# Projection reordered, one expert's layernorm moved later, and a block closed by semaphores

### What does this kernel compute?

```python
qkv = (x @ Wqkv + bqkv).reshape(B, L, 3, n_heads, head_dim)
scores = jnp.einsum('bqhd,bkhd->bhqk', q, k) / math.sqrt(head_dim)
scores = scores + slopes[None, :, None, None] * bias[None, None]      # -|i - j| * slope
probs = jax.nn.softmax(scores, axis=-1)
out = jnp.einsum('bhqk,bkhd->bqhd', probs, v).reshape(B, L, D) @ Wout + bout
...
logits = jnp.einsum('bsh,eh->bse', x, router_w) + router_b            # top 2 of 8, cap 512
h = jax.nn.relu(jnp.einsum('ceh,ehi->cei', inputs, experts_inter))
out = jnp.einsum('cei,eih->ceh', h, experts_out) * in_w[..., None]
combined = jnp.zeros_like(x_flat).at[used_idx].add(out.reshape(-1, hidden))
...
x = _layernorm(x + attention(x)); x = _layernorm(x + moe(x))
```

### What does the change do?

- Projection: the four query/key blocks and four value tiles of a chunk alternate; the turning of the next chunk comes before the norms' product. Waits that were preset by semaphore increments at the start are left out for the first chunk. ScalarE's exponentials for the near blocks, the turned rows' scaling and the first item's loads are spread over the chunks in pieces. The biases of queries, keys and output are loaded as 6 rows and turned by TensorE; Wqkv is loaded in two parts. The second item's stack loads go to the attention's SyncE stream, and the wait for the last stores of the parts to before item 16.
- Experts: the sixth expert's late layernorm (statistics, root, scale, rows) is done in one piece after the seventh's relu and the last rows of the sums; the groups of rows whose roots are taken together end at 2, 5 and 8 chunks.
- The expert block is made with `no_gpsimd_drain=True`.

```diff
         def _(sp):
+            sp.dma_start(w[:, :, 0:2 * D], wqkv[:, 0:2 * D].rearrange("(k p) n -> p k n", p=P)).then_inc(w_in, 16)
+            sp.dma_start(bias_rows[0:QK_BIASES, :], bqkv[0:2 * D].rearrange("(m p) -> m p", p=P)).then_inc(bias_in, 16)
+            sp.dma_start(bias_rows[QK_BIASES:BIASES, :], bout.rearrange("(m p) -> m p", p=P)).then_inc(bias_in, 16)
             sp.dma_start(nslope[:, :], slopes).then_inc(slopes_in, 16)
-            sp.dma_start(w[:, :, 0:3 * D], wqkv.rearrange("(k p) n -> p k n", p=P)).then_inc(w_in, 16)
-            sp.dma_start(bcol[:, :], bqkv[0:2 * D].rearrange("(m p) -> p m", p=P),
-                         allow_slow_non_contiguous=True).then_inc(bcol_in, 16)
...
-                if n == SHIFT_AT + 2:
-                    for m in range(4):
-                        sp.wait_ge(parts_out[m], 16 * (QG + 1))
-                    sp.wait_ge(turn_out, 32)
-                    b, h = ITEMS[1]
-                    load_stacks(sp, t, parts_dram, q_pos, k_pos, h, b, 1, ROW_POS)
-                    load_shift_rows(sp, t, shift_dram, h, b, 1)
-            for m in range(4):
-                sp.wait_ge(parts_out[m], 16 * (NCH + 1))
             sp.wait_ge(blank_out, 48)
...
-            for n in range(NCH):
-                i, par = divmod(n, 2)
-                qk(i, par)
...
-                v_product(i, par, 0)
-                if n < NCH - 1:
-                    v_product(i, par, 1)
-                if 0 < n < NCH - 1:
-                    transposes(i + par, 1 - par)
...
-                norms(i, par)
+            for n in range(1, NCH - 1):
+                for m in range(4):
+                    qk(n, m)
+                    values(n, m)
+                transposes(n + 1)
+                norms(n)
...
+            for n in range(1, NCH - 1):
+                top_norm_of(n - 1, 0)
+                take_rest(n, 0)
+                add_v(n, 0)
+                top_norm_of(n - 1, 1)
+                shift_steps(n, 0)
+                take_rest(n, 1)
+                lo(n, 0)
+                add_v(n, 1)
...
             for n, (b, h) in enumerate(ITEMS):
-                if n < 2:
+                if n < 1:
                     continue
                 k = n % STACKS
                 if (b, h) == ITEMS[H]:
                     sp.wait_ge(t["shift_out"], 32)
+                    for m in range(4):
+                        sp.wait_ge(t["parts_out"][m], 16 * NCH)
...
-        GROUP_ENDS = (0, 3, 6, NCH)
+        GROUP_ENDS = (0, 2, 5, NCH)
...
-        with nc.Block() as block:
+        with nc.Block(no_gpsimd_drain=True) as block:
...
-                    if e >= LATE:
-                        if e == EX - 1:
-                            for n in range(GROUP_ENDS[2], NCH):
-                                normalise(n)
-                        for s in range(ST):
-                            late_root(e, s)
-                            late_normalise(e, s)
-                            if e == LATE and s == 0:
-                                root(0)
-                            if e == LATE and s < GROUP_ENDS[1]:
-                                normalise(s)
+                    if e == LATE:
+                        root(0)
+                        normalise(0)
+                        normalise(1)
+                        root(1)
+                        normalise(2)
+                normalise(6)
+                normalise(7)
+                late_root(LATE, 0, ST)
+                for s in range(ST):
+                    late_normalise(LATE, s)
+                for s in range(ST):
+                    late_root(EX - 1, s, s + 1)
+                    late_normalise(EX - 1, s)
...
+                def second_late():
+                    late_statistics(LATE, 0, ST)
+                    late_scales(LATE, 0, ST)
+                    wait_for_late(EX - 1)
+                    for s in range(ST):
+                        add_late(EX - 1, s)
+                        late_statistics(EX - 1, s, s + 1)
+                        late_scales(EX - 1, s, s + 1)
```

More of the change, by code:

```diff
@@ L240, in load_k_stack, with load_k_piece @@
+def load_k_piece(sp, t, parts_dram, k_pos, h, b, k, piece):
     k_st, stack_in = t["k_stack"][k], t["stack_in"][k]
     head = slice(h, h + 1) if isinstance(h, int) else bass.ds(h, 1)
[L242 to L248, removed]
@@ L253, in load_stacks @@
 def load_stacks(sp, t, parts_dram, q_pos, k_pos, h, b, k, q_row):
-    load_q_stack(sp, t, parts_dram, q_pos, h, b, k, q_row)
-    load_k_stack(sp, t, parts_dram, k_pos, h, b, k)
+    for piece in range(Q_PIECES):
+        load_q_piece(sp, t, parts_dram, q_pos, h, b, k, q_row, piece)
+    for piece in range(K_PIECES):
+        load_k_piece(sp, t, parts_dram, k_pos, h, b, k, piece)
 def load_shift_rows(sp, t, shift_dram, h, b, k):
@@ L277, in widen_shift @@
     dve.wait_ge(step, at + 4)
[L278 to L281, removed]
+def widen_shift(dve, t, b, part):
+    dve.tensor_tensor(t["shift_wide"][:, b, part, :], t["shift_zeros"][:, :],
+                      t["shift_parts"][:, part, b:b + 1].broadcast_to([H, CH]), ALU.add).then_inc(t["shift_done"], 1)
 def load_route_weights(sp, t, bout, router_b):
@@ L314, in project_phase @@
         w_outT = sb("w_outT", [P, 2, D], F32)
+        bias_rows = sb("bias_rows", [BIASES, P], F32)
         b_col = sb("b_out_columns", [P, 2], F32)
         b_wide = sb("b_out_wide", [P, 2, P], F32)
-        bcol = sb("bias_qk_columns", [P, 4], F32)
+        bcol = sb("bias_qk_columns", [P, QK_BIASES], F32)
         bv = sb("bias_v_rows", [P, DX], F32)
-        split = [sb(f"split{m}", [P, 3, CH], BF16) for m in range(4)]
         rest = [sb(f"rest{m}", [P, CH], F32) for m in range(4)]
-        w_in = sem("w_in")
-        bcol_in = sem("bias_qk_columns_in")
+        square = [sb(f"square{m}", [P, CH], BF16) for m in range(4)]
+        heads_of = sb("heads_of_rows", [P, 2, H], BF16)
+        norm_max = sb("norm_max", [H, 2, NCH], F32)
+        top_norm = sb("top_norm", [H, 2, B], F32)
+        bound = sb("bound", [H, B], F32)
+        worst = sb("worst", [H, 1], F32)
+        okay = sb("okay", [1, 1], F32)
+        product = sb("norm_product", [H, B], F32)
+        blank = sb("blank", [P, ST, ROW], F32)
+        turn = [sb(f"turn{half}", [TURN_HEADS * POS, L], BF16) for half in range(2)]
+        split, parts_out = t["split"], t["parts_out"]
+        shift, shift_w, zeros = t["shift"], t["shift_wide"], t["shift_zeros"]
+        shift_done, shift_out = t["shift_done"], t["shift_out"]
+        dist, nslope, near = t["distance"], t["minus_slopes"], t["near_bias"]
+        w_in = sem("w_qk_in")
+        w_v_in = sem("w_v_in")
+        bias_in = sem("bias_rows_in")
+        bias_T = sem("bias_rows_turned")
         bv_in = sem("bias_v_rows_in")
@@ L396, in _, with store_parts @@
[L396 to L401, removed]
+            def store_parts(n, m):
+                sp.wait_ge(lo_done, n * 4 + m + 1)
+                sp.dma_start(parts_dram[m // 2, :, (m % 2) * 8:(m % 2) * 8 + 8, :, n * CH:(n + 1) * CH]
+                             .rearrange("p h d n -> (h d) p n"), split[m][:, :, :]).then_inc(parts_out[m], 16)
@@ new lines, in _ @@
+                if n == 0:
+                    sp.wait_ge(blank_done, 1)
+                    for rows, width in ((z_dram, ROW), (acc_dram, D), (weights_dram, E)):
+                        sp.dma_start(rows[NT:NT + ST, :, :].rearrange("t p n -> p t n"), blank[:, :, 0:width])\
+                          .then_inc(blank_out, 16)
+                    load_route_weights(sp, t, bout, router_b)
+                if n == TURN_CHUNK - 2:
+                    for half in range(2):
+                        heads = slice(half * TURN_HEADS, (half + 1) * TURN_HEADS)
+                        sp.dma_start(turn[half][:, :], k_pos[heads, LEFT, 3:, :]).then_inc(turn_in, 16)
@@ L410, in _ @@
+                if n == TURN_CHUNK:
+                    sp.wait_ge(turn_done, TURN_PIECES)
+                    for half in range(2):
                         sp.dma_start(t["turn_rows"][half * TURN_HEADS:(half + 1) * TURN_HEADS, :, :]
                                      .rearrange("h r n -> (h r) n"), turn[half][:, :]).then_inc(turn_out, 16)
-                if n == SHIFT_AT + 1:
-                    sp.wait_ge(shift_done, 1)
+                if n == SHIFT_CHUNK:
+                    sp.wait_ge(shift_done, 3)
@@ L455, in v_product, with qk @@
[L455 to L461, removed]
+            def qk(n, m):
+                if m == 0:
+                    pe.wait_ge(xT_a, n + 1)
+                    pe.wait_ge(xT_v, n + 1)
+                if n >= 1:
+                    pe.wait_ge(rest_done, (n - 1) * 4 + m + 1)
+                    if m >= 2:
+                        pe.wait_ge(n_done, (n - 1) * 2 + m - 1)
+                for k in range(2):
+                    mm = pe.matmul(ps[:, 2 + m, :], w[:, k, m * P:(m + 1) * P], xT[n % 2][:, k, :],
+                                   start=(k == 0), stop=(k == 1))
```

(246 more changed lines are left out.)

335 lines of the change are left out of this document (141 added, 194 removed).

### What did one profiled run look like?

One profiled execution on the slowest core, in us unless ns is written; L12 is line 12 of the kernel. 1 busy time (PEld: TensorE's weight loads), 2 busy tenths in 40 slices (PEclk: granted clock), 3 DMA queues, 4 the chain that ended last, 5 costly groups with the idle time before them and its releaser, 6 DMA issues. The chain is left out here.

```text
span 1148.9 us, 35288 instructions
## 1 busy us (share of the span) xinstructions
PE 1050.4 (91%) x15369; PEld 659.8 (57%) x15369; DVE 441.9 (38%) x1020; ACT 826.2 (72%) x833; POOL 305.0 (27%) x454
## 2 busy tenths in 40 slices
PE   6888799999999999999899999999969289999984
PEld 3444365665675655576555756746548246666644
DVE  3666614533432422225234623324336711111262
ACT  3453399999999999999799999999945264111153
POOL 3222111222121111112221521211311155555522
PEclk9999899999999999999899999999989589999997
DMA  7354412223112111112322121210216246444742
GB/s 221 120 174 148 147 38 62 62 68 75 55 53 65 49 40 44 41 43 78 116 69 59 46 76 48 61 50 15 79 22 244 54 125 181 112 111 111 223 161 92
DMA packets 77022, 104.51 MB, mean 91 GB/s; under 512 B 14520, under 2 KB 63040, under 8 KB 76864
## 3 DMA queue, kind: packets, MB, share of 16 engines
q1 hardware_dynamic: 66224, 87.94, 24.9%
q0 software_dynamic: 6080, 9.06, 3.8%
q10 hardware_dynamic: 4560, 5.19, 1.6%
HBM read 66.49 MB, written 31.48 MB: 85 GB/s over the span
## 5 line engine op out<-in xcount | busy, mean ns | idle before, releaser
L907 ACT ACTIVATE prob<-ps 128x1536 f32<-128x1536 f32 (+4 forms) x504 | 667.0, 1466 | 39.4 <-PE ps L863 37.9
L863 PE MATMUL ps<-q_stack,k_stack 111*32 111x512 bf16 (+17 forms) x6848 | 430.1, 311 | 17.5 <-ACT prob L907 8.6
L887 PE MATMUL ps<-prob,v_head 128*32 128x128 f32 (+7 forms) x7228 | 430.9, 341 | 0.0
L863 PEld LDWEIGHTS ps<-q_stack,k_stack 111*32 111x32 bf16 (+5 forms) x6848 | 215.6, 97 | 204.7 <-ACT prob L907 114.7
L887 PEld LDWEIGHTS ps<-prob,v_head 128*32 128x32 f32 x7228 | 243.4, 110 | 78.5 <-issue 17.6
L918 POOL TENSOR_TENSOR prob<-prob,near_bias 128x128 f32<-128x128 f32 x256 | 125.6, 495 | 550.5 <-ACT prob L907 550.2
L918 DVE TENSOR_TENSOR prob<-prob,near_bias 128x128 f32<-128x128 f32 x256 | 86.3, 344 | 447.7 <-ACT prob L907 447.6
L936 DVE RECIPROCAL o_rec<-o_den 128x128 f32<-128x128 f32 x128 | 112.9, 922 | 0.6
L1599 PE MATMUL ps<-xeT,w 128*128 128x512 f32 x224 | 100.8, 608 | 5.1 <-ACT hT L1677 4.4
L1613 PE MATMUL ps<-w,hT 128*128 128x256 f32 x448 | 97.9, 379 | 0.0
L1677 ACT ACTIVATE hT<-ps 128x512 f32<-128x512 f32 x28 | 16.7, 596 | 109.6 <-PE ps L1599 109.6
(11 more groups left out here) (162 smaller groups left out, 577.8 us busy)
## 6 DMA issues: line engine op xcount, KB each, us to landing
qk_parts<-split SPq DMA_DIRECT2D x32, 384.0 KB, 2.9
w<-L_ffn_experts_inter_dram SPq DMA_DIRECT2D x7, 1024.0 KB, 6.4
w<-n_L_ffn_experts_out_dram SPq DMA_DIRECT2D x7, 1024.0 KB, 9.9
q_stack<-qk_parts SPq DMA_DIRECT2D x31, 192.0 KB
k_stack<-qk_parts SPq DMA_DIRECT2D x31, 192.0 KB
z_rows<-v SPq DMA_DIRECT2D x8, 516.0 KB, 3.4
xin<-in_L_attn_x_dram ACTq DMA_DIRECT2D x8, 512.0 KB, 3.7
heads<-o_out SPq DMA_DIRECT2D x128, 32.0 KB, 2.4
```

The source lines that it names most:

```text
L863: mm = pe.matmul(ps[k:k + keys, SLOT_BANKS * (c % 2) + bank, col:col + z - a], k_st[n % STACKS][0:rows, kb * P + k:kb * P + k + keys], q_s ...
L887: mm = pe.matmul(ps[32 * g:32 * g + 32, 6 + n % 2, column:column + width * times], vh[n % 2][:, kb, :], moving, start=g not in begun, stop ...
L907: act.activation(prob[:, c % RING, 0:at + z - a], ps[:, bank:bank + SLOT_BANKS, :].rearrange("p c n -> p (c n)")[:, 0:at + z - a], ACT.Exp ...
```

### What were the times without the change?

| what | value |
|---|---|
| median of 3 runs | 1151.32 us (1146.88 to 1151.95) |
| profiled execution, its time | 1150.59 us |
| its span | 1148.9 us |
| mean granted TensorE clock | 0.966 |
| TensorE matmul busy | 1050.4 us, 91% |
| ScalarE busy | 826.2 us, 72% |
| VectorE busy | 441.9 us, 38% |
| GpSimd busy | 305.0 us, 27% |
| first instruction of attention's TensorE stream | at 138.29 us |

### What was expected?

The prediction took TensorE to set the projection's pace without being kept full. It summed 1151.3 - 15 (projection) - 6 (experts) - 2 (closing without the drain) = 1128 us, and said 1129 us, range 1120 to 1139.

### Did it help?

The kernel now needs 2.9% less time.

The changed kernel takes 1116.32 us (median of 4 runs, 1115.72 to 1117.33) beside 1151.41 us of the kernel before in the same runs. The ratio is 0.9705, with a 95% interval of 0.968 to 0.973: faster by 2.95%, some 34 us (35 us by the medians), where 22 us had been forecast. The span of the profiled execution fell from 1148.9 to 1114.3 us, by 34.6 us.

A forecast was written before the change was run, and what follows sets the result against it.

The forecast's parts named there:

- 9 us from the value wait: Projection: of the 10.3 us in seven chunks that the value product waits for VectorE to empty two banks, 9 us go.
- What the order does: Projection: one value tile behind each query/key block gives VectorE time to empty a bank; the 9 us rest on this.
- I charge nothing: Second item's loads, moved behind the first item: its score work hides them, so they were put at no cost.
- 1.5 us more: Projection's end: it no longer waits for its last stores, a gain of 1.5 us.
- Start and chunk 0: Projection: biases as rows and a split weight load start the first product 3.5 us sooner; 1 us more inside chunk 0.
- The seventh expert: Expert block: later layernorm removes TensorE's 4.41 us wait and some 1.6 us of lowered clock; last stores move along: 6 us.
- Closing without the drain may give 2 us: End of the expert block: the span ends 7.6 us after the last store's issue; leaving out the drain may give 2 us.
- The other side: Projection: finer interleaving makes in-order engines wait at every block, 2 us per chunk; with expert gain lost, 1165 us; slower 0.02.

### Why was the prediction right in direction and wrong in size?

The forecast was 1129 us (1120 to 1139); 1116.3 us were measured. The forecast added up 23 us: 15 us in the projection, 6 us in the experts and 2 us at the end. The span fell by 34.6 us: 20.8 us before the first score, 6.0 us in the seventh expert, 5.8 us behind the last store, and 2 us elsewhere. The steps that failed are terms of that sum. The wait for the value banks was put at 9 us, and chunks 1 to 6 gave 13.1 us; closing without the drain was put at 2 us and gave 5.8 us; start and chunk 0 were put at 4.5 us and gave 5.8 us. These make up 9 of the 11.6 us that the sum missed. One step was wrong in kind: the moved loads were put at nothing and the last stores at 1.5 us, each by itself, while the two put back together cost 8.6 us.

The main cause of the measured gain is the projection, and there the order: TensorE no longer waits for VectorE in its chunks. It could keep that gain whole only because the last stores and the second item's loads no longer stand before the first score. With the old order put back alone the scores began 12.25 us later and the ratio to the kernel before was 0.9837 and not 0.9705; with the loads and the final wait put back alone they began 8.6 us later and the ratio was 0.9803. The two overlap and do not add up to the 20.8 us. The edits to the start and chunk 0, and the later layernorm, were not run by themselves; what is said of them is read from the traces.

- **"9 us from the value wait": right mechanism, mis-sized; it gave 13.1 us.** I took most of the wait that the profile names, 10.3 us, and stopped. A chunk fell from 14.34 to 12.48 us, by 1.86 us where a wait of 1.60 us is named. VectorE's order alone, in the kernel before, brought a chunk to 12.9 us, 1.44 us less; the other 0.42 us came with the rest of the change, in which TensorE's alternating order stands, and no run separates it further. And 2.03 us before chunk 5 were filed in the trace of the kernel before under "issue", a wait without a cause. VectorE's own stream has the cause: it widens the shift for 1.88 us just before it copies the turned x.

  ```profile
  89.54 1.88 DVE L279 TENSOR_TENSOR shift_wide<-shift_zeros,shift_parts 16x512 bf16<-16x512 bf16 x3
  91.35 0.67 DVE L643 COPY xT<-ps 128x512 f32<-128x512 f32 x1
  ```

  In the changed kernel that work stands in pieces between the blocks, and chunk 5 starts without a wait. Two runs bear this out: with only VectorE's value tiles moved, and the widening left before the copy, the 2.03 us stayed; with the old order put back but the widening behind the copy, chunk 5 started without them (its first product at 85.92 us, behind one of 1.03 us begun at 84.95).
- **What the order does: confirmed, and it is VectorE's order in the main.** In the kernel before VectorE empties a value bank only after its last relay:

  ```profile
  115.00 1.56 DVE L637 TENSOR_TENSOR split<-rest,split 128x512 bf16<-128x512 f32 x2
  116.49 0.76 DVE L656 TENSOR_TENSOR v<-ps,bias_v_rows 128x265 f32<-128x265 f32 x2
  ```

  The eight value matmuls had begun at 113.41 us and the next ones could start only at 116.96 us. With those two tiles taken between the relays in chunks 1 to 6, and nothing else changed, the wait vanished in five chunks of six, and the kernel took 1142.97 beside 1149.44 us. The Trainium skill ("Perfetto Trace Analysis", section "Optimization Strategy") says that a gap which repeats on the engine that should be full can mean that SBUF or PSUM does not suffice for the next tile. Here the repeating 1.60 us gap was indeed a wait for a PSUM bank, but two banks were enough once VectorE came to them in time.
- **"I charge nothing" for the moved loads, "1.5 us more" for the last stores: wrong in kind.** I treated them as two small terms to be added. Put back into the changed kernel, the wait for the last stores delays the first score by 1.2 us alone and the loads by 2.9 us alone, but both together by 8.6 us. With the wait alone, SyncE issues the last four stores in 0.37 us each, the last issue ends at 114.82 us, and they have landed 2.2 us later, at 117.0 us. With the loads as well, eleven loads hold SyncE for 6.2 us (103.46 to 109.70 us) ahead of these stores; the four issues take 0.41, 2.11, 3.56 and 1.66 us, the last ends at 117.62 us, and they land 6.8 us later, at about 124.4 us. So 2.8 us of the delay are later issues and 4.6 us a longer way from the last issue to the landing; what holds either, the traces do not name. In all five kernels with the wait the first score follows the landing by 1.6 to 1.7 us. The kernel before is one of them: its landing takes 5.4 us after the last issue, and this is what stands behind the 4.3 us that TensorE's own list left without a name. So its projection's end was already set by transfers, and faster chunks alone would have been paid back in part: VectorE's order alone moved chunk 7 by 7.35 us and the scores by 4.8 us. The Trainium skill ("DMA: Bandwidth & Descriptors", section "Issuing engines are not separate DMA queues") calls the time that an engine needs to issue a transfer usually small relative to the transfer. The trace agrees where no loads stand ahead (0.37 us for a store of 384 KB) and not where they do (up to 3.56 us for the same store).
- **Start and chunk 0: both sizes off, in opposite directions.** The start was put at 3.5 us and gave 1.6 us: the rows of x landed for the first turning at 6.77 us and not 4.66 us, which ate part of what the biases as rows and the smaller weight load may have given. The weights are now asked for as early as x; whether this is why x comes later, no run shows. Chunk 0 was put at 1 us and gave 4.2 us; its waits for the router's columns (1.45 us) and within its 16 value matmuls (5.53 us in one group before; 2.03 and 1.95 us in two groups after) were all in the trace of the kernel before. By luck they nearly cancel: 4.5 us forecast, 5.8 us measured.
- **The seventh expert: right, term by term.** The 4.41 us wait for ScalarE's relu is gone, and the clock that fell behind it no longer falls. Before, the granted clock was 0.72 over 1107 to 1113 us, a mean of its two levels (1.2 and 2.4 GHz); after, it is 1.00 over 1077 to 1092 us. The row of the kernel before (the third value from the end is the granted clock):

  ```profile
  1107.00:1113.00 6.00, 5.13 (x8) 2.21 (x9) 2.28 (x11) 3.36 (x8) 2.62 (x4) 0.72 0.32 111
  ```

  From the first of the seventh's first products to its second products 20.10 us became 14.07 us: 6.0 us, of which 4.4 us are the wait and 1.6 us the clock, as forecast. The clock's part is not there in every execution: with only the drain left out of the kernel before, the wait was 3.70 us, the clock stayed at 1.00, and the stretch took 17.70 us; with only VectorE's order changed it took 20.48 us. All five runs with the later layernorm have 14.07 us. So the layernorm was worth 3.6 to 6.4 us by the execution that it is compared with. The last store moved along, and 0.7 us more.
- **"Closing without the drain may give 2 us": mis-sized by 3.8 us.** The flag that leaves the drain out (`no_gpsimd_drain=True`), put alone into the kernel before, cut the end behind the last store from 8.62 to 2.85 us, the whole 5.8 us of the change, and the time from 1149.44 to 1144.82 us. I could have had a better bound from the kernel before: its earlier group of last stores was seen to have landed 2.3 us after its last issue had ended, by the idle time that follows it on GpSimd, so that of the 7.6 us behind the last issue some 5 us were no transfer.
- **The other side** (finer interleaving makes in-order engines wait for each other, 2 us per chunk) did not occur: TensorE is busy for all 25.00 us of two chunks. Its 1165 us also needed more than was said: 16 us of cost and 2 us of gain at the end give 1165 us only if the 6 us forecast for the start, chunk 0 and the projection's end are lost too.

### What carries over to other kernels?

A wait that the profile names is not the size of what a better order gives (here 1.60 us were named in a chunk, the feeding engine's order alone gave 1.44 us and the whole change 1.86 us): compare the whole period of a stage with the busy time of its pacing engine, and look up unnamed waits in the stream of the engine that feeds it. Before adding gains, ask what ends the stage once its engine is faster: loads and a final wait that cost 2.9 and 1.2 us alone cost 8.6 us together, and they would have taken back much of the gain that the new order made. An order within one issuing stream counts too: stores that the next phase waits for should not stand behind loads that it does not need yet. Where a block's last instruction is far from its end, try its closing by itself.

### What did the runs show of the hardware?

- Closing this block without GpSimd's drain took 5.8 us from the end in two kernels (8.62 to 2.85 us, and 8.62 to 2.78 us), with GpSimd still waiting for the landing of its stores.
- With the weights asked for as early as x and on another queue (both at 0.82 us, before at 1.27 and 0.95 us), the first 512 KB of x were there for TensorE at 6.77 us and not 4.66 us; no run isolates the cause.
- The cost of a wait for stores depended on what stood ahead of them in the same stream: 1.2 us without loads ahead, 5.75 us with them (126.08 - 120.33).
- The issue of one 384 KB store held SyncE for 0.37 us with no loads just ahead, and for up to 3.56 us right behind eleven loads; from the last of four such issues to their landing 2.2 us passed without the loads, and 5.4 to 7.9 us in the four kernels with them.
